# Two attention heads as 64-row tiles side by side, steps of two banks, the second mask on GpSimd, and a new slot table

**Profiler page.** The page is one execution under the profiler, slowest core; times in us unless marked ns, Lnnn a source line. Parts: engine busy times, 40 slices in busy tenths (PEclk is TensorE's granted clock), DMA queues, the critical chain, the costliest instruction groups (busy, mean ns, idle before and its releaser), DMA issues. The chain is left out here.

```text
span 1622.4 us, 23129 instructions
## 1 busy us (share of the span) xinstructions
PE 1412.0 (87%) x8000; PEld 1098.9 (68%) x8000; DVE 814.0 (50%) x1974; ACT 637.7 (39%) x1108; POOL 260.0 (16%) x362
## 2 busy tenths in 40 slices
PE   5466989989898898989968639999999999999997
PEld 4244756667566675755645337979797979797986
DVE  5565857678676776766634224242423232323322
ACT  3041554546455463553534235151515151515140
POOL 4252315132241412413000000000000000000000
PEclk9676999999989999898988859999999999999999
DMA  2013122322323223232322051010101010101000
GB/s 80 14 41 103 66 89 83 118 77 81 107 78 109 85 70 105 81 107 68 111 63 84 9 204 37 1 40 1 39 0 39 0 39 0 39 0 39 5 10 13
DMA packets 47517, 94.67 MB, mean 58 GB/s; under 512 B 4304, under 2 KB 26064, under 8 KB 47056
## 3 DMA queue, kind: packets, MB, share of 16 engines
q1 hardware_dynamic: 42832, 80.61, 15.3%
q0 software_dynamic: 3456, 12.58, 2.6%
q10 hardware_dynamic: 1152, 0.52, 0.1%
HBM read 59.63 MB, written 33.55 MB: 57 GB/s over the span
## 5 line engine op out<-in xcount | busy, mean ns | idle before, releaser
L566 ACT ACTIVATE pt<-bank 128x512 f32<-128x512 f32 x320 | 190.3, 597 | 163.8 <-PE bank L982 159.1
L773 DVE TENSOR_REDUCE mxs<-bank 128x1 f32<-128x512 f32 (+2 forms) x384 | 183.2, 507 | 96.3 <-PE bank L966 89.9
L965 PE MATMUL bank<-kS,qS 96*128 96x512 f32 (+3 forms) x512 | 192.0, 419 | 33.4 <-DVE mxs L773 27.4
L981 PE MATMUL bank<-qS,kS 98*128 98x512 f32 (+3 forms) x512 | 183.1, 402 | 38.4 <-DMA qS<-nmT 37.8
L965 PEld LDWEIGHTS bank<-kS,qS 96*128 96x128 f32 x512 | 110.6, 216 | 41.5 <-DVE mxs L773 21.3
L981 PEld LDWEIGHTS bank<-qS,kS 98*128 98x128 f32 x512 | 105.4, 206 | 49.0 <-DMA qS<-nmT 39.0
L1249 ACT ACTIVATE exact<-bank 128x512 f32<-128x512 f32 x80 | 47.9, 599 | 202.6 <-PE bank L1448 199.5
L1347 DVE TENSOR_TENSOR h_l<-exact,h_h 128x512 fp32r<-128x512 f32 x80 | 55.1, 692 | 132.7 <-ACT h_h L1250 132.3
L966 PE MATMUL bank<-mask_q,ident 128*128 128x128 bf16 x512 | 119.0, 242 | 0.0
L982 PE MATMUL bank<-mask_k,ident 128*128 128x128 bf16 x512 | 116.9, 239 | 0.0
L1362 DVE SCALAR_TENSOR_TENSOR xr_sb<-bank,wts,xr_sb 128x192 f32<-128x192 f32 x128 | 47.5, 413 | 129.2 <-PE bank L1462 129.2
(11 more groups left out here) (220 smaller groups left out, 3022.8 us busy)
## 6 DMA issues: line engine op xcount, KB each, us to landing
qS<-q_dram SPq DMA_DIRECT2D x64, 256.0 KB
kS<-k_dram SPq DMA_DIRECT2D x64, 256.0 KB
x_sb<-in_x POOLq DMA_DIRECT2D x8, 512.0 KB, 7.4
x_dram<-u POOLq DMA_DIRECT2D x8, 512.0 KB, 3.5
xr_dram<-xc POOLq DMA_DIRECT2D x8, 512.0 KB, 4.5
q_dram<-zT_h SPq DMA_DIRECT2D x16, 256.0 KB
q_dram<-zT_l SPq DMA_DIRECT2D x16, 256.0 KB
k_dram<-sq SPq DMA_DIRECT2D x16, 256.0 KB, 2.7
```

What stands on the lines that cost most here:

```text
L566: activation(pt[:, k % PTS, :], st_bank[k % 2][:], ACT.Exp).then_inc(exp_done, 1)
L773: last = nc.vector.tensor_reduce(m[:, h * 4 + i:h * 4 + i + 1], t[:, c:c + w], AX.X, ALU.max)
L965: mm(t[:, c:c + w], qS[0:SR, s, h, i * P:(i + 1) * P], kS[0:SR, s, h, 0:w], start=True, stop=False)
L981: mm(t[:, c:c + w], kS[0:SR + 2, s, h, j * P:(j + 1) * P], qS[0:SR + 2, s, h, j * P:T], start=True, stop=False)
```

**Starting point.**

| what | value |
|---|---|
| time, median of 3 runs | 1619.75 us (1616.82 to 1622.84) |
| profiled execution: its own time | 1624.05 us |
| profiled execution: span | 1622.4 us |
| TensorE matmul busy | 1412.0 us (87%) |
| VectorE busy | 814.0 us (50%) |
| ScalarE busy | 637.7 us (39%) |
| GpSimd busy | 260.0 us (16%) |
| 512-column score matmuls (second form) between 300 and 600 us | 48, 16 for each batch |

**Task.**

```python
h = _rms(x, n1_w)
heads = lambda w_: (h @ w_.T).reshape(B, T, HEADS, HD).transpose(0, 2, 1, 3)
q = _rms(heads(wq), qn_w)
k = _rms(heads(wk), kn_w)
v = heads(wv)
scores = jnp.einsum('bhqd,bhkd->bhqk', q, k) * HD ** (-0.5)
scores = jnp.where(causal[None, None], scores, -jnp.inf)
attn = jax.nn.softmax(scores, axis=-1)
ao = jnp.einsum('bhqk,bhkd->bhqd', attn, v).transpose(0, 2, 1, 3).reshape(B, T, C) @ wo.T
```

**Patch.** The pairs are read in quads of four heads. Two heads of a pair lie in rows 0 to 63 and 64 to 127 of the stacks, with 48 contraction rows each (50 with the maximum), and their matmuls follow each other as 64-row tiles into two banks. A step holds both banks: one exponential of 1,024 columns, one maximum over both. There are 20 steps a batch in each form where there were 40 units, on even slots for the exponential's form and on odd slots for the maximum's. The two banks of a form belong to one step. The mask for the maxima is one matmul per bank; the mask for the exponentials becomes a select on GpSimd after the exponential, ahead of the value sums. The stacks hold all eight pairs instead of four, the stack loads move to the end of the SyncE program of a turn, and the slots of all other pieces are laid out anew; the normalised input of a turn is made in that turn instead of at the end of the one before.

```diff
@@ -139,14 +139,18 @@
     NQUAD = H // 4
     ZM = 64
     DO = D - ZM
-    SR = 96
-    SLOTS = 4
+    HALF = 64
+    SR = 3 * HD
     PTS = 20
-    UNITS = 5
+    QSTEPS = 5
+    STEPS = NQUAD * QSTEPS
+    LEAD = 8
+    TURN = 2 * STEPS
...
-    q_dram, k_dram = scratch[2:4]
+    q_dram = scratch[2].rearrange("b r l d h t -> b r (l d h) t").rearrange("b r (h l d) t -> b r h l d t", h=2, l=2)
+    k_dram = scratch[3].rearrange("b r d l h t -> b r (d l h) t").rearrange("b r (h l d) t -> b r h l d t", h=2, l=2)
...
-        banks = [psum(f"bank{i}") for i in range(8)]
+        mx = ctx.enter_context(nc.psum_tensor("mx", [P, 2, T], F32))
+        st = ctx.enter_context(nc.psum_tensor("st", [P, 2, T], F32))
+        banks = [psum(f"bank{i}") for i in range(4)] + [mx[:, 0, :], mx[:, 1, :], st[:, 0, :], st[:, 1, :]]
...
-            qS, kS = sb("qS", [P, SLOTS, 2, T], F32R), sb("kS", [P, SLOTS, 2, T], F32R)
-            mxs = sb("mxs", [P, 2, 8])
-            nm = sb("nm", [P, 2, 16], F32R)
-            nmT = sb("nmT", [16, 2, P], F32R)
+            qS, kS = sb("qS", [P, NPAIR, T], F32R), sb("kS", [P, NPAIR, T], F32R)
+            mxs = sb("mxs", [P, 2, 16])
+            nm = sb("nm", [P, 2, 32], F32R)
+            nmT = sb("nmT", [32, 2, P], F32R)
...
-            MT = 1
-            FRONT = {"zt": [1, 1], "in": [3, 5, 7, 9, 11, 12, 13, 14], "ht": [0, 0], "gate": [19],
-                     "qk": [2, 4, 6, 8], "v": [26, 27, 28, 29], "qt": [15, 16, 17, 18], "out": [22, 24]}
-            ODD = {"pv-": [0], "ot-": [3], "t-": [7, 9], "wo-": [12, 17], "pv": [14, 25, 34], "ot": [22, 28, 37],
-                   "mt": [UNITS * p + MT for p in range(NPAIR)]}
-            SILU, Y, STATS_OUT, X1, HZ, STATS, NORM = 17, 20, 27, 29, 35, 36, 39
-            GUESS, NEWTON, SCALE = 10, (11, 11), 12
+            FRONT = {"zt": [4, 4], "in": [7, 8, 9, 10, 11, 12, 13, 14], "ht": [0, 0], "gate": [20],
+                     "qk": [2, 3, 5, 6], "v": [28, 29, 30, 31], "qt": [11, 12, 15, 15], "out": [24, 26]}
+            ODD = {"pv-": [1], "ot-": [6], "t-": [8, 10], "wo-": [12, 17], "pv": [13, 22, 32], "ot": [16, 26, 36],
+                   "mt": [5, 15, 25, 35]}
+            SILU, Y, STATS_OUT, X1, HZ, STATS, NORM = 18, 22, 28, 30, 37, 38, 3
+            GUESS, NEWTON, SCALE = 8, (8, 9), 9
+            PLACE_V, MAKE_U, PRODUCTS, SCALE_OUT, LOAD_X, SCALES_X1, STORE_X1, SCALES_X = 2, (5, 6, 7, 8, 9, 10), 19, 29, 33, 34, 36, 39
...
+            MAX_STEPS, ST_STEPS = steps(True), steps(False)
             pt_at = {}
-            for n, unit in enumerate(ST_UNITS):
-                for h, j, c, w in unit:
-                    pt_at[h, j] = (n, c, w)
+            for n, step in enumerate(ST_STEPS):
+                for e, j, c, w in step:
+                    pt_at[e, j] = (n, c, w)
+
+            def pt_slot(k):
+
+                return 2 * (k % (PTS // 2))
+
+            def diagonals(ap, n, descending):
+
+                blocks = ap.rearrange("p (n x) -> p n x", x=P)
+                if n in (0, 3):
+                    return blocks[:, 3:4, :] if descending else blocks[:, 0:1, :]
+                if n in (1, 4):
+                    return blocks[:, 2:4, :] if descending else blocks[:, 0::3, :]
+                return blocks[:, 1::2, :] if descending else blocks[:, 0::2, :]
...
+                        for h in range(2):
+                            top = h * HALF
+                            q = q_dram[one(b), pair, h].rearrange("b l d t -> b (l d) t")
+                            kh, kl = (k_dram[one(b), pair, h, part] for part in range(2))
+                            sp.dma_start(qS[top:top + HALF, pair, :].bitcast(F32), q.to_broadcast([2, 2 * HD, T])).then_inc(stacked[pair], 16)
+                            sp.dma_start(kS[top:top + 2 * HD, pair, :].bitcast(F32), kh.to_broadcast([2, HD, T])).then_inc(stacked[pair], 16)
+                            sp.dma_start(kS[top + 2 * HD:top + SR, pair, :].bitcast(F32), kl.rearrange("b d t -> (b d) t")).then_inc(stacked[pair], 16)
...
                     def turn(t, tail, att, nxt, qkv, mix):
-                        for p in range(NPAIR):
-                            if p == 3 and qkv is not None and att is None:
-                                store_qk(t, qkv)
-                            if p == 3 and qkv is not None and att is not None:
-                                store_qk(t, qkv)
-                            if p == 1 and tail is not None:
-                                load_residual(t, tail)
-                            if of_pair(att, nxt, p + 4) is not None:
-                                stack(*of_pair(att, nxt, p + 4))
-                            if p == 3 and tail is not None:
-                                store_xr(t, tail)
+                        if tail is not None:
+                            load_residual(t, tail, mix)
+                        if qkv is not None:
+                            store_qk(t, qkv)
+                        if tail is not None:
+                            store_xr(t, tail)
+                        if nxt is not None:
+                            for pair in range(NPAIR):
+                                stack(nxt, pair)
...
+                    def mask_later(b, k):
+
+                        pool.wait_ge(exp_done, b * STEPS + k + 2)
+                        alone(pool, passed)
+                        for h in range(2):
+                            blocks = diagonals(pt[:, pt_slot(k) + h, :], k % QSTEPS, False)
+                            last = nc.gpsimd.affine_select(out=blocks, in_=blocks, compare_op=ALU.is_ge, fill=0.0, base=0,
+                                                           pattern=[[0, blocks.shape[1]], [1, P]], channel_multiplier=-1)
+                        last.then_inc(masked, 1)
...
+                        for slot in range(TURN):
+                            if att is not None and slot % 2 == 0 and slot > 0:
+                                mask_later(att, slot // 2 - 1)
+                            if slot == PLACE_V and att is not None:
+                                place_v(t, att, tail)
+                            if mix is not None:
+                                if slot in MAKE_U:
+                                    make_u(mix, MAKE_U.index(slot))
+                                if slot == PRODUCTS:
+                                    products(mix)
+                                if slot == SCALE_OUT:
+                                    scale_out(mix)
+                                if slot == LOAD_X and has_next(mix):
+                                    load_x(mix + 1)
+                                if slot == SCALES_X1:
+                                    scales_of_x1(mix)
+                                if slot == SCALES_X and has_next(mix):
+                                    xlink.batch(mix + 1)
+                                    scales_of_x(mix + 1)
+                                if slot == STORE_X1:
+                                    store_x1(mix)
                         if att is not None:
-                            place_v(t, att, tail)
-                        if mix is not None:
-                            b = mix
-                            link.batch(b)
-                            pool.wait_ge(silu_done, b + 1)
-                            for c in range(IC):
-                                last = tt(sz[:, c, :], sz[:, c, :], xc[:, c, :], ALU.mult)
-                            last.then_inc(p_ready, 1)
-                            pool.wait_ge(stats, b * 3 + 2)
-                            alone(pool, passed)
-                            link(ts(sm[:, 6, :], mvf[:, :, 1], EPS_LN, None, op0=ALU.add))
-                            tt(sm[:, 2, :], sm[:, 6, :], half[:], ALU.pow).then_inc(scales, 1)
-                            if has_next(b):
-                                load_x(b + 1)
-                            pool.wait_ge(stats, b * 3 + 3)
-                            alone(pool, passed)
-                            two_norms(link, mv1, sm[:, 3, :], sm[:, 4, :], EPS_RMS)
-                            if has_next(b):
-                                xlink.batch(b + 1)
-                                scales_of_x(b + 1)
-
-                            normed(xin, u, mv1, 3).then_inc(xin_ready, 1)
-                            pool.dma_start(of_batch(x1_dram, b), u[:]).then_inc(x1_stored, 16)
-                            pool.wait_ge(xin_ready, b + 1)
-                            alone(pool, passed)
-                            pool.dma_start(of_batch(xr_dram, b), xin).then_inc(xin_stored, 16)
+                            mask_later(att, STEPS - 1)
...
-                    def exps(b, pair, n):
-                        k = pair * UNITS + n
-                        act.wait_ge(st_full, b * PU + k + 1)
-                        activation(pt[:, k % PTS, :], st_bank[k % 2][:], ACT.Exp).then_inc(exp_done, 1)
...
+                    def exps(b, k):
```

(171 more changed lines are left out.)

127 lines of the change are left out of this document (51 added, 76 removed).

**After the run.** The edit cost 2.0% of the run time.

The changed kernel takes 1652.27 us (median of four runs, 1647.53 to 1654.04) against 1618.28 us for the kernel before on the same chip: 1.0202 times, 95% interval 1.0167 to 1.0237. The whole interval lies above 1, so the kernel became slower, by about 2%.

The account below looks back on a forecast made before the run. TensorE, busy 91 us of 100, was taken to bound the attention stage; 17 us of gain less 10 us gave 7 us a turn, 56 us in all, hence 1563 us, range 1505 to 1630.

Parts of the forecast that it names:

- 17 us of gain: Score matmuls and masks in attention: overlapping tiles cut 34 us a turn to about 17, masks that leave included.
- The lump for waits: Attention turn: 10 us a turn taken off the 17 us gain, leaving 7 us a turn, 56 us in all.
- TensorE sets the pace of the attention stage: Attention stage: TensorE busy 91 us of 100 at clock 0.97, VectorE 74, ScalarE 52, GpSimd 29.
- Two heads side by side halve 34 us of score matmuls and masks to 17: Eight pairs at 4.3 us take 34 us a turn; if 64-row tiles overlap, about 17; gain bounded at about 130 us.
- changing between 64 and 128 rows: Score matmuls on TensorE: changing tile height may cost TensorE time as well; no size given.
- Half of the gain goes to waits for one double bank instead of two alternating ones: Attention steps: TensorE waits for the whole previous step's exponential or maximum; less than half of about 130 us expected.
- nearly as tight as TensorE: Attention stage: VectorE, busy 74 of 100, was to become nearly as tight as TensorE.
- The selects add an estimated 18 us a turn to GpSimd, and the value sums wait for them: Forty selects a turn, 0.28 us per 128 columns, add 18 us to GpSimd, in order with its norms; value products wait.
- The strongest way to the other side: Tiles do not overlap, only 2.6 us of masks a turn go, new waits of 6 us: about 1645 us; slower had 0.16.

**Why the prediction was wrong.**

The kernel was forecast to fall to 1563 us; it rose to 1652, 1.0202 times the time before (1.0167 to 1.0237). **The main cause is standing time of TensorE that the new order of work brought, 12.1 us more in a turn (one batch's attention with its neighbours' projections), against 6.1 us of busy time saved.** In the forecast's own sum, 17 us of gain less 10 us of waits a turn, the gain is the term that failed: 6.1 us came of the 17. The lump for waits was 2 us short, and not for the waits that it was put down to. The largest single wait is 6.4 us a turn: the last value sums of a batch wait for the last selects, which GpSimd runs behind 10 us of norms and storing. With those selects put ahead of that work, and nothing else changed but the order within that work, the kernel took 1619.72 us, 0.9995 of the time before (0.9969 to 1.0021). With one group of transposes moved two slots later as well, it took 1603.82 us, 0.9876 (0.9829 to 0.9923). So the loss against the time before comes from two places of the order, and with both mended the gain was still 1.2% where 3.5% had been forecast.

Point by point:

- *TensorE sets the pace of the attention stage.* Right as read before the change: it was busy 91 us of 100. After the change it is busy 80 of 100 and waits for others.
- *Two heads side by side halve 34 us of score matmuls and masks to 17.* This step failed. The tiles overlap, but a pair starts 0.33 us after a full-height matmul where 0.23 is usual, and the next full-height matmul starts 0.42 us after the pair. The Trainium skill, "TensorEngine Tiling (Array Packing)", section "Key Properties", says that changing the tiling mode drains TensorE; the trace fits this with the later start of the pair (0.33 us instead of 0.23), though it does not show the draining itself. At full clock a step of 1,024 columns whose two matmuls overlap costs 0.52 us, and the same step with matmuls over 98 rows one after the other costs 0.48 us. At half clock the tiles are worth up to 0.3 us a step (0.72 us to the next matmul instead of 1.02). A kernel with such full-height matmuls in place of the tiles, whose scores mix two heads and serve for the time alone, took 1650.64 us, the same within the intervals, though at a clock of 0.86 instead of 0.83. The scores with their masks came to about 24 us a turn by the distances at full clock, 10 less than estimated for before, and none of that came from the tiles. The second mask's matmuls are part of it (put back on TensorE, they raised its busy time by 2.6 us a turn); the rest is put down to fewer, longer steps, which no run separates. The warning that changing between 64 and 128 rows may cost TensorE time as well stood in the prediction without a price, and was not taken as a rival that eats the gain of the overlap.
- *Half of the gain goes to waits for one double bank instead of two alternating ones.* This was the wrong wait. TensorE's waits for the maxima grew from 11.5 to 17.4 us in five turns, 1.2 us a turn, and waits for the exponentials are not among the listed ones. VectorE, which was to become nearly as tight as TensorE, was busy 64 us of 100 after the change.
- *The selects add an estimated 18 us a turn to GpSimd, and the value sums wait for them.* The load was right: GpSimd's busy time grew from 29.0 to 44.4 us a turn, 15 us. That the sums wait was named too, but priced only inside a lump of 10 us for all waits; the wait is 6.4 us a turn. GpSimd is far from full; what counts is what stands in front of the last select when its exponential is done. The diff shows it: the storing (slot 36) and the norms (slot 39) stand before the last select of the turn, and the sums that need it stand in slot 1 of the next turn.
- *The new slot table* had no price at all in the prediction. The transposes of the first value sum came to slot 16, right ahead of an output projection in slot 17 that uses the same single bank; TensorE waits 3.6 us a turn there and then for the gate's activations, 16.9 us in five turns instead of 9.3. With the transposes in slot 18 the kernel took 1629.22 us, 1.0026 of the time before (0.9997 to 1.0056). The wait for the bank stayed, but ScalarE ran the activations beside it and the gate's wait fell to 0.8 us.
- *The clock* was taken as it was. It fell from 0.94 to 0.83 over five turns, to half (1.2 GHz) in the stretches with the waits. What that cost can be estimated from the kernel with both rearrangements: nearly the same matmuls (2536 records instead of 2548) took 409.2 us of busy time at 0.89 instead of 427.0 us at 0.83, 3.6 us a turn. So part of what the change saved was lost again to the clock. It was not the wait for the selects that pulled the clock down: at the border of two turns the clock was at half from 353 us, 10 us ahead of that wait, and with the selects put ahead alone TensorE's busy time fell by only 0.5 us a turn, with the transposes moved alone by 2.5 us.
- *The strongest way to the other side* had about the right time, 1645 us, but half the wrong reason: it had the tiles not overlap, and they do. Its second half, new waits of 6 us a turn, is what the trace shows as 12; and it let only 2.6 us of busy time go where 6.1 went. The two misses offset each other, so that its time came close is partly luck.

How much of the 34 us by which the kernel became slower each wait costs by itself is settled for the selects (1619.72 us without their wait). For the bank in slot 17 the run with the transposes moved shows the sum of a changed wait, an earlier gate and a faster clock, and these were not told apart.

**What to carry to other kernels.**

Work that moves to an engine with time to spare must be priced by its place in that engine's order: see what stands ahead of it when its input is ready, and when its consumer runs dry. For tiles of half height among full-height matmuls, measure the distance into and out of the pair, not the duration of its records; whether many tile matmuls in a row would pay, no run here tried. After laying out slots anew, look for neighbours that share one buffer, and compare the waits of the bottleneck engine over whole turns: here those listed sum to 105.6 us in five turns, against 104.6 us of idle time.

**What the runs showed of the hardware.**

Two matmuls of 512 columns over rows 0 to 63 and 64 to 127 ran side by side (one record of 0.49 us, where a single full-height one has 0.40), yet at full clock a visit of one pair between full-height matmuls cost 0.52 us, about as much as 1,024 columns one after the other (0.48 us). At half clock the next matmul came 0.72 us after the pair of tiles and 1.02 us after the full-height pair. On GpSimd two selects over 128 columns of 128 rows took 0.54 us, two over 256 columns 0.77 and 0.84 us.
